# Attention's one-hots and products with one operand in PSUM, and the neighbour sum added to 128 columns that begin at its first node

## The chip, the cores and the metric

The kernel runs on one core of one Trainium2 chip. The metric is the device time of one execution in microseconds (us); the median of three runs before the change is 2952.67 us. The engines are named as in the profile: PE (TensorE) with its weight loads PEld, DVE (VectorE), ACT (ScalarE), POOL (GpSimd) and SP (SyncE, which issues DMAs).

## The reference

Two graph layers over 3750 nodes and 120000 edges, each followed by a residual sum and a layer norm over 256 features.

```python
x = _layernorm(x + _L0_gnn_ref(x, ..., src, dst, edge_type_8), axis=-1)
x = _layernorm(x + _L1_gnn_ref(x, ..., src, dst), axis=-1)
# L0, attention over the edges, 4 heads of 64, 8 relations
feat_all = jnp.einsum('ni,rhid->rnhd', inputs, conv_weights)
e = jax.nn.leaky_relu(el + er, negative_slope=LEAKY_SLOPE)
m = jax.ops.segment_max(e, edge_dst, num_segments=N_NODES)
ex = jnp.exp(e - m[edge_dst])
h = jax.ops.segment_sum(alpha[..., None] * feat_src_e, edge_dst, num_segments=N_NODES)
# L1, normalized neighbour sum, then a mixture of 64 experts, top 2
m = jax.ops.segment_sum(h[src], dst, num_segments=n) * jax.lax.rsqrt(deg_in)[:, None]
x = (m @ W_gc + b_gc) + (feats @ W_res + b_res)
y = x + _moe_ff(x, Wg, bg, w1, b1, w2, b2)
```

The edges are sorted by destination.

## The kernel before

The stages follow each other: `setup_phase` (records of the edges), `table_phase` (features of all nodes and relations, stored to DRAM), `attention_phase`, `norm_phase`, `conv_phase` (the neighbour sum), `moe_phase`, `output_phase`.

**Attention.** The edges are cut into blocks of 128, a block for each destination tile that it touches; 24 blocks make a chunk, there are 44 chunks, and a chunk has 6 groups of 4 blocks of one destination tile. Two chunks are in flight, in the buffers `gat` 0 and 1. The order on each engine is written out by hand in a function `chunk`, and one loop holds it on each engine:

- POOL gathers the features of each block's sources from DRAM, one indirect DMA a block (L681). It waits for the indices of the chunk (`idx_ready`) and, before blocks 0, 8 and 16, for matmuls of the chunk two before (`mm_done`, L679). SP waits for each of the 24 landings and then signals the chunk once (L692, L693).
- DVE makes one-hots of the destination inside its tile (`one_hot`, L791), two of the six groups a chunk early. `edge_er` (L797 to L806) selects the destination's part of the score, with one operand in PSUM in L801. `scores` (L814, waiting for the gathered rows) and `scans` (L831 to L833) and the first part of `chunk` give the maximum per destination by scans over 96 rows. `scale` (L844) multiplies three of four blocks of a group by `ex`, ACT the fourth (L714). `add` (L854) adds a group's sum from PSUM to the accumulator.
- PE turns the one-hots (`turn`, L958) into `pt`, which has two banks of PSUM; ACT copies them out (`copy`, L702) and widens the unturned ones (L706); `pick_er` (L968) multiplies. `stay_warm` (L992) is 12, 4 and 8 matmuls with no use of the result. L1016 turns the carries for DVE's scan L889. `sums` (L1000) are the matmuls that sum the scaled rows of a group.
- ACT takes the exponential into `ex` (L742), which releases DVE's products, then makes the indices of the chunk after next (L719), then takes it into the `gat` columns (L745).

```python
if n >= 2:
    pe.wait_ge(copied, NGR * k + n - 1)
...
act.wait_ge(exin_ready, k + 1)
a.activation(ex[:, :, :], exin[:, :, :], ACT.Exp).then_inc(ex_ready, 1)
```

**Neighbour sum.** 44 tiles of 128 virtual nodes, 8 steps (q) each. POOL and ACT widen the keys and sources (L1358, L1360, L1441), DVE compares them with an iota in PSUM (L1383, L1385), PE builds an adjacency (L1491, 8 matmuls a step) and multiplies it with the node features (L1501, 30 a tile). At q = 3 PE combines the tile before (`combine`, L1512: two f32 matmuls, which the profile shows as four passes) with a one-hot `comb` of the virtual node's place (DVE, `comb_hot`, L1391, at q = 1), and DVE adds the result to the transposed accumulator (`add`, L1406, at q = 7). The combine is 256 columns wide, the two tiles of 128 nodes that begin with the tile of the virtual tile's first node; `C.vt0` holds that tile's number and `C.vcol` each virtual node's column. Both come from `setup_phase` (L307 to L324).

Of the kernel before, what the change touches and what calls it, by code (L numbers as in the profile page):

```python
# [5 lines left out]
ALU = mybir.AluOpType  # L6
# [78 lines left out]
def setup_phase(nc, C, D):  # L85

    ctx, sems = ExitStack(), []
    with ctx:
# [47 lines left out]
        node = sb("node_of_vnode", [P, VT])  # L136
        nodei = sb("node_i", [1, VT], I32)
        vt0 = sb("vt0_f", [1, VT])
# [89 lines left out]
        def _(dve):  # L228
# [15 lines left out]
            for j, e in enumerate((P - 1, 0)):  # L244
# [64 lines left out]
                                          vid[:, :].rearrange("p (c j) -> p j c", j=2), ALU.mult, ALU.add))  # L309
            c.link(v.tensor_copy(nodei[:, :], node[0:1, :]))  # L310
            c.link(v.tensor_scalar(C.vt0[:, :], nodei[:, :], 7, None, ALU.arith_shift_right))
            c.link(v.tensor_copy(vt0[:, :], C.vt0[:, :]))
            dve.sem_inc(vt0_ready, 1)
# [8 lines left out]
            dve.wait_ge(vt0_spread, 1)  # L322
            c.link(v.scalar_tensor_tensor(C.vcol[:, :], pcount[:, 256:256 + VT], -float(P), node[:, :],
                                          ALU.mult, ALU.add))  # L324
# [251 lines left out]
def attention_phase(nc, C, D):  # L576
# [7 lines left out]
    with ctx:  # L584
# [36 lines left out]
        exin = sb("exin", [P, H, CH])  # L621
        pt = ctx.enter_context(nc.psum_tensor("pt", [P, 2, 1024], BF16))
        per = ctx.enter_context(nc.psum_tensor("per", [P, 2, 512], F32))
        psd = ctx.enter_context(nc.psum_tensor("psd", [P, 512], F32))
        prow = ctx.enter_context(nc.psum_tensor("prow2", [P, 512], F32))
        pacc = ctx.enter_context(nc.psum_tensor("pacc", [P, 2, 512], F32))
# [23 lines left out]
        exin_ready = sem("exin_ready")  # L650
        ex_ready = sem("ex_ready")
        scaled = sem("scaled")
        mm_done = sem("mm_done")
# [42 lines left out]
        def _(act):  # L696
            a = nc.scalar

            def copy(k, u, n):

                act.wait_ge(turned, NGR * k + n + 1)
                a.activation(hott[:, G * n:G * n + G, :], pt[:, n % 2, 0:G * P].rearrange("p (b e) -> p b e", e=P),  # L702
                             ACT.Copy).then_inc(copied, 1)

                a.activation(hot[u][:, G * n:G * n + G, :], hotb[:, G * n:G * n + G, :], ACT.Copy  # L706
                             ).then_inc(hot_long, 1)
# [23 lines left out]
            def chunk(k, u, more, more2):  # L731
                if more:
                    act.wait_ge(er_ready, k + 1)
                    copy(k + 1, 1 - u, 0)
                    copy(k + 1, 1 - u, 1)
                act.wait_ge(fac_ready, k + 1)
                a.activation(fac[:, 1, :], fac[:, 0, :], ACT.Exp).then_inc(facm_ready, 1)
                if more:
                    copy(k + 1, 1 - u, 2)
                    copy(k + 1, 1 - u, 3)  # L740
                act.wait_ge(exin_ready, k + 1)
                a.activation(ex[:, :, :], exin[:, :, :], ACT.Exp).then_inc(ex_ready, 1)  # L742
                if more2:
                    indices(k + 2, u)
                a.activation(gat[u][:, :, F:FW].rearrange("p b h -> p h b"), exin[:, :, :], ACT.Exp)  # L745
                act.wait_ge(ex_ready, k + 1)
                for n in range(NGR):
                    scale(u, n)
                    if more and n < 2:
                        copy(k + 1, 1 - u, n + 4)  # L750
                if more:
                    start(k + 1)

            indices(0, 0)
            indices(1, 1)
# [12 lines left out]
        def _(dve):  # L768
# [19 lines left out]
            def one_hot(k, n):  # L788

                dve.wait_ge(hot_long, NGR * k + n + 1)  # L790
                v.tensor_tensor(hotb[:, G * n:G * n + G, :], col(part(C.locf, k, G * n, G), P),  # L791
                                across(C.iota[:, :], G), ALU.is_equal).then_inc(hot_ready, 1)

# [43 lines left out]
            def chunk(k, u, more, more2):  # L837
                c = Chain(dve, ch2, k * N2)

                def scale(n):  # L840

                    b, m = G * n, G - 1
                    gv = gat[u][:, b:b + m, 0:F].rearrange("p b (h d) -> p b h d", h=H)
                    v.tensor_tensor(gv, gv, ex[:, :, b:b + m].rearrange("p h (b o) -> p b h o", o=1)  # L844
                                    .to_broadcast([P, m, H, HD]), ALU.mult).then_inc(scaled, 1)
# [83 lines left out]
                add(NGR - 1)  # L929

            for n in range(NGR):
                one_hot(0, n)
# [14 lines left out]
        def _(pe):  # L947
# [4 lines left out]
            def turn(k, n):  # L952

                pe.wait_ge(hot_ready, NGR * k + n + 1)
                if n >= 2:
                    pe.wait_ge(copied, NGR * k + n - 1)
                for j in range(G):
                    last = t_.transpose(pt[:, n % 2, j * P:(j + 1) * P], hotb[:, G * n + j, :], identb[:, :])  # L958
                last.then_inc(turned, 1)
# [334 lines left out]
def conv_phase(nc, C, D):  # L1294

    ctx, sems = ExitStack(), []
    with ctx:
# [3 lines left out]
        def sem(name):  # L1301
# [8 lines left out]
        identb = sb("identb0", [P, P], BF16)  # L1310
        iof = sb("iota_2p", [P, 2 * P])
        lowx = [sb(f"low_wide{u}", [P, Q, P], BF16) for u in range(GQ)]
# [5 lines left out]
        vout = [sb(f"vout{u}", [P, F]) for u in range(2)]  # L1318
        comb = [sb(f"comb{u}", [P, 2 * P]) for u in range(2)]
        pb = ctx.enter_context(nc.psum_tensor("p_adj", [P, NBK, 512], F32))  # L1320
# [21 lines left out]
        acct = C.acc[:, :, :].rearrange("p a b -> p (a b)")[:, 0:2 * (NT + 1) * P].rearrange(  # L1342
            "p (c t n) -> p c t n", c=2, n=P)

# [4 lines left out]
        def _(g):  # L1349
            g.iota(iob[:, :], [[0, P]], base=0, channel_multiplier=1,  # L1350
                   allow_small_or_imprecise_dtypes=True).then_inc(consts, 1)
            g.iota(iof[:, :], [[1, 2 * P]], base=0, channel_multiplier=0,
                   allow_small_or_imprecise_dtypes=True).then_inc(consts, 1)
# [22 lines left out]
        def _(dve):  # L1376
# [11 lines left out]
            def comb_hot(k, u):  # L1388

                dve.wait_ge(comb_done, k + 1)  # L1390
                v.tensor_scalar(comb[u][:, :], iof[:, :], cut(C.vcol, k, 1), None, ALU.is_equal  # L1391
                                ).then_inc(comb_ready, 1)
# [7 lines left out]
            def add(k, u):  # L1400

                t = dve.value_load(cut(C.vt0, k, 1), min_val=0, max_val=NT - 1)
                dve.wait_ge(comb_done, k + 3)
                dve.wait_ge(acc_added, k + 2)
                rows = acct[:, :, bass.ds(t, 2), :]
                v.tensor_tensor(rows, rows, pc[:, :].rearrange("p (c t n) -> p c t n", c=2, t=2), ALU.add  # L1406
                                ).then_inc(acc_added, 1)
# [13 lines left out]
            dve.sem_inc(vout_ready, 2)  # L1421
            dve.wait_ge(consts, 2)
            v.tensor_copy(identb[:, :], C.ident[:, :]).then_inc(ident_ready, 1)
# [59 lines left out]
        def _(pe):  # L1483
# [22 lines left out]
            def combine(k, u):  # L1506
# [4 lines left out]
                for j in range(2):  # L1511
                    last = t_.matmul(pc[:, j * 2 * P:(j + 1) * 2 * P], vout[u][:, j * P:(j + 1) * P], comb[u][:, :],  # L1512
                                     start=True, stop=True)
# [12 lines left out]
            pe.sem_inc(comb_done, 2)  # L1526
            pe.wait_ge(consts, 2)
            pe.wait_ge(ident_ready, 1)
# [829 lines left out]
```

## Time and profile before

| | us |
|---|---|
| runs | 2948.44, 2955.05, 2952.67 (median 2952.67) |
| the profiled execution, its own time | 2948.13 |
| its span, first to last instruction | 2946.4 |
| PE busy | 2354.3 (80%) |
| PEld busy | 1776.4 (60%) |
| DVE busy | 1887.8 (64%) |
| ACT busy | 1249.3 (42%) |
| POOL busy | 1725.8 (59%) |
| mean granted TensorE clock | 0.874 |

The shares are averages over stages with different limits; what bounds a stage is read from its own rows. A row of the groups by line gives the line, engine, operation, tiles written and read, shapes and count, then the busy time, the mean of one in ns, the idle time of the engine just before, and what ended most of it. An f32 matmul stands as two rows.

### The profile page before, as it was taken

Reading aid. Unit: us, or ns where it says so; the run is one execution under the profiler, and the core shown is the slowest. Engines: PE = TensorE matmul, PEld = TensorE weight load, DVE = VectorE, ACT = ScalarE, POOL = GpSimd, SP = SyncE. Lnnn points to the kernel's source line nnn. Section 1 sums busy time; section 2 is a strip of 40 time slices with the busy share of each in tenths; the row PEclk is TensorE's granted clock in tenths of the full one; section 3 lists DMA queues with packets and bytes.
Section 4 is the critical chain, followed back from the end, with each engine's and each line's share of the span. In section 5 each row is a group of like instructions: output and inputs, shape, how many; then the busy total and the mean of one; then the engine's idle time right before and its main releaser. Section 6 shows DMA issues by size and latency. Waiting matters only on the chain. (4 is left out here: it accounts for less than half of the span.)

```text
span 2946.4 us, 55727 instructions
## 1 busy us (share of the span) xinstructions
PE 2354.3 (80%) x16134; PEld 1776.4 (60%) x16135; DVE 1887.8 (64%) x4082; ACT 1249.3 (42%) x3147; POOL 1725.8 (59%) x1936
## 2 busy tenths in 40 slices
PE   2899767887887887887887872599999949999882
PEld 1455456676676676666666662366565529988632
DVE  6777566666666666666666665899998443221247
ACT  0233334444453443444444441888888213222202
POOL 1000277777777777777777756599997263323260
PEclk9899878888898888888888886699999979999855
DMA  6243333333333333333333321000000219999631
GB/s 211 108 159 155 140 94 101 100 102 102 101 101 101 103 99 100 103 100 101 102 100 103 101 70 51 1 0 0 0 0 0 88 37 309 336 331 327 221 91 52
DMA packets 166706, 331.60 MB, mean 113 GB/s; under 512 B 27961, under 2 KB 110150, under 8 KB 162566
## 3 DMA queue, kind: packets, MB, share of 16 engines
q0 software_dynamic: 61488, 165.33, 20.5%
q1 hardware_dynamic: 84582, 146.34, 14.5%
q10 hardware_dynamic: 20592, 19.41, 1.9%
q8 instruction: 19, 0.31, 0.0%
q14 instruction: 25, 0.20, 0.0%
HBM read 268.42 MB, written 62.56 MB: 112 GB/s over the span
## 5 line engine op out<-in xcount | busy, mean ns | idle before, releaser
L681 POOL DMA_INDIRECT gat<-feature_table,gidx x1056 | 1073.9, 1017 | 627.6 <-ACT gidx L719 307.4
L1000 PE MATMUL pacc<-gat,hot 128*128 128x261 f32 x2112 | 591.1, 438 | 2.6 <-DVE gat L844 1.8
L1000 PEld LDWEIGHTS pacc<-gat,hot 128*128 128x128 f32 x2112 | 452.3, 222 | 86.9 <-DVE gat L844 2.1
L1501 PE MATMUL p_dense<-h_parts,adj 128*128 128x512 f16 x1320 | 343.7, 381 | 0.0
L968 PE MATMUL per<-er,hott 128*128 x2112 | 277.0, 277 | 26.0 <-ACT hott L702 26.0
L968 PEld LDWEIGHTS per<-er,hott 128*128 128x128 f32 x2112 | 267.9, 197 | 37.6 <-issue 33.6
L714 ACT ACTIVATE gat<-gat,ex 128x64 f32<-128x64 f32 x1056 | 264.4, 334 | 0.0
L844 DVE TENSOR_TENSOR gat<-gat,ex 128x768 f32<-128x768 f32 x264 | 250.8, 964 | 1.9 <-ACT ex L742 0.3
L854 DVE TENSOR_TENSOR acc<-acc,pacc 128x261 f32 x264 | 111.7, 423 | 201.6 <-PE pacc L1000 157.7
L1383 DVE TENSOR_TENSOR hot_low<-low_wide,iota_in_psum 128x1024 bf16<-128x1024 bf16 x352 | 237.4, 674 | 1.5 <-PE iota_in_psum L1529 0.4
L1358 POOL COPY key_wide<-step_key 128x480 bf16 (+1 forms) x352 | 198.0, 582 | 39.8 <-PE p_adj L1491 39.8
L549 PE MATMUL pfeat<-conv_w,xt 128*128 128x512 f32 x480 | 220.5, 603 | 0.7 <-DVE xt L508 0.6
L977 PE MATMUL psd<-ident,scores 128*96 128x128 f32 x44 | 19.6, 445 | 252.1 <-DVE scores L820 252.1
L1451 ACT ACTIVATE adj<-p_adj 128x480 f16<-128x480 f32 x352 | 191.4, 573 | 38.1 <-PE p_adj L1491 35.8
L702 ACT ACTIVATE hott<-pt 128x512 f32<-128x512 bf16 x264 | 155.4, 589 | 118.6 <-PE pt L958 118.5
L1758 ACT ACTIVATE h<-pmg,b1t 128x128 f32<-128x128 f32 x352 | 100.6, 368 | 242.0 <-PE pmg L2054 242.0
L1441 ACT ACTIVATE low_wide<-step_low 128x1024 bf16 (+1 forms) x176 | 186.2, 1060 | 3.8 <-PEq L82 3.8
L2054 PE MATMUL pmg<-xbt,w 128*128 128x128 f32 x1408 | 176.1, 279 | 12.1 <-DVE xbt L1933 11.9
L1360 POOL COPY low_wide<-step_low 128x1024 bf16 (+1 forms) x176 | 184.7, 1049 | 0.0
L1491 PEld LDWEIGHTS p_adj<-hot_key,hot_low 128*128 128x128 bf16 x2816 | 130.3, 98 | 88.5 <-DVE hot_key L1385 11.2
L2054 PEld LDWEIGHTS pmg<-xbt,w 128*128 128x128 f32 x1408 | 168.6, 194 | 17.4 <-DVE xbt L1933 15.9
L724 ACT ACTIVATE sdrows<-psd 96x256 f32<-96x256 f32 x44 | 16.7, 381 | 377.5 <-PE psd L978 377.5
(404 smaller groups left out, 4092.4 us busy)
## 6 DMA issues: line engine op xcount, KB each, us to landing
w<-in_L_gnn_w SPq DMA_DIRECT2D x176, 512.0 KB, 5.6
feature_table<-trow SPq DMA_DIRECT2D x30, 1040.0 KB
gat<-feature_table,gidx POOLq DMA_INDIRECT x1056, 2.8
expert_rows<-yb ACTq DMA_DIRECT2D x88, 128.0 KB, 5.2
expert_rows<-zero_row ACTq DMA_DIRECT2D x15, 512.0 KB
token_rows<-x SPq DMA_DIRECT2D x6, 640.0 KB, 3.4
x_sb<-in_x SPq DMA_DIRECT2D x1, 3712.0 KB
out<-x_sb SPq DMA_DIRECT2D x5, 640.0 KB
```

The lines of the kernel that those rows point to most:

```text
L549: last = nc.tensor.matmul(pfeat[:, q, :], xt[u][:, k, :], w[:, k, q * 512:(q + 1) * 512], start=(k == 0), stop=(k == 1))
L681: g.indirect_dma_start(gat[u][:, b, 0:FW], None, D.tab.rearrange("n (r f) -> (n r) f", f=FW), bass.IndirectOffsetOnAxis(ap=gidx[u][:, b:b ...
L714: last = a.activation(row, row, ACT.Copy, scale=ex[:, h, j:j + 1])
L844: v.tensor_tensor(gv, gv, ex[:, :, b:b + m].rearrange("p h (b o) -> p b h o", o=1) .to_broadcast([P, m, H, HD]), ALU.mult).then_inc(scaled, 1)
L968: last = t_.matmul(per[:, j // 16, (j % 16) * R * H:(j % 16 + 1) * R * H], hott[:, j, :], C.er[:, bass.ds(t, 1), :].rearrange("p o r -> p ...
L1000: last = t_.matmul(pacc[:, n % 2, 0:GW], hot[u][:, G * n + j, :], gat[u][:, G * n + j, 0:GW], start=(j == 0), stop=(j == G - 1))
L1358: g.tensor_copy(keyx[slot][:, :, :], col(cut(C.key, Q * n, Q), KEY)).then_inc(key_wide, 1)
L1383: v.tensor_tensor(hotlow[q % NBK][:, :, :], lowx[q][:, :, :], across(iop[:, 0:P], Q), ALU.is_equal)
L1441: a.activation(lowx[slot][:, :, :], col(cut(C.low, Q * n, Q), P), ACT.Copy).then_inc(low_wide, 1)
L1451: a.activation(adj[u][:, :, QV * q:QV * q + QV], pb[:, q % NBK, 0:Q * KEY].rearrange("p (v h) -> p h v", h=NHI), ACT.Copy).then_inc(adj_re ...
L1501: last = t_.matmul(pd[:, u, :], adj[u][:, hi, :], C.hp[:, hi, :, :].rearrange("p k f -> p (k f)"), start=(hi == 0), stop=(hi == NHI - 1))
L2054: last = t_.matmul(pm[:, u % 2, j * P:(j + 1) * P], w1[u][:, q, j * P:(j + 1) * P], ext[u][:, q, :], start=(q == 0), stop=(q == 1))
```

## The change

In `setup_phase` the first node of a virtual tile, not its tile's number, is stored and spread over the partitions. In `conv_phase` the combine, its one-hot and its sum are 128 columns wide and begin at that node; the accumulator is addressed by node. The iota of 256 columns is gone; the one of 128 in `C.iota` is used. In `attention_phase` `pt` has one bank, the freed bank takes a copy of the iota that ACT makes once at the start, and the one-hots read that. ACT takes a further exponential, into columns 400 to 495 of the bank of `psd`, before the one that releases DVE, and DVE's products read it there; ACT's own products still read `ex`.

```diff
 # setup_phase
-            c.link(v.tensor_copy(nodei[:, :], node[0:1, :]))
-            c.link(v.tensor_scalar(C.vt0[:, :], nodei[:, :], 7, None, ALU.arith_shift_right))
-            c.link(v.tensor_copy(vt0[:, :], C.vt0[:, :]))
+            v.tensor_copy(C.vt0[:, :], node[0:1, :])
+            c.link(v.tensor_copy(vt0[:, :], node[0:1, :]))
...
-            c.link(v.scalar_tensor_tensor(C.vcol[:, :], pcount[:, 256:256 + VT], -float(P), node[:, :],
+            c.link(v.scalar_tensor_tensor(C.vcol[:, :], pcount[:, 256:256 + VT], -1.0, node[:, :],
 # attention_phase
-        pt = ctx.enter_context(nc.psum_tensor("pt", [P, 2, 1024], BF16))
+        pt = ctx.enter_context(nc.psum_tensor("pt", [P, 1024], BF16))
+        piota = ctx.enter_context(nc.psum_tensor("iota_psum", [P, 512], F32))
...
+        pex = psd[:, 400:400 + ROWS].rearrange("p (h b) -> p h b", h=H)
...
-                a.activation(hott[:, G * n:G * n + G, :], pt[:, n % 2, 0:G * P].rearrange("p (b e) -> p b e", e=P),
+                a.activation(hott[:, G * n:G * n + G, :], pt[:, 0:G * P].rearrange("p (b e) -> p b e", e=P),
...
                 act.wait_ge(exin_ready, k + 1)
+                a.activation(pex, exin[:, :, :], ACT.Exp)
                 a.activation(ex[:, :, :], exin[:, :, :], ACT.Exp).then_inc(ex_ready, 1)
...
+            a.activation(piota[:, 0:P], C.iota[:, :], ACT.Copy).then_inc(piota_ready, 1)
             indices(0, 0)
...
                 v.tensor_tensor(hotb[:, G * n:G * n + G, :], col(part(C.locf, k, G * n, G), P),
-                                across(C.iota[:, :], G), ALU.is_equal).then_inc(hot_ready, 1)
+                                across(piota[:, 0:P], G), ALU.is_equal).then_inc(hot_ready, 1)
...
-                    v.tensor_tensor(gv, gv, ex[:, :, b:b + m].rearrange("p h (b o) -> p b h o", o=1)
+                    v.tensor_tensor(gv, gv, pex[:, :, b:b + m].rearrange("p h (b o) -> p b h o", o=1)
...
+            dve.wait_ge(piota_ready, 1)
             for n in range(NGR):
                 one_hot(0, n)
...
-                if n >= 2:
-                    pe.wait_ge(copied, NGR * k + n - 1)
+                if n >= 1:
+                    pe.wait_ge(copied, NGR * k + n)
                 for j in range(G):
-                    last = t_.transpose(pt[:, n % 2, j * P:(j + 1) * P], hotb[:, G * n + j, :], identb[:, :])
+                    last = t_.transpose(pt[:, j * P:(j + 1) * P], hotb[:, G * n + j, :], identb[:, :])
 # conv_phase
-            "p (c t n) -> p c t n", c=2, n=P)
+            "p (c n) -> p c n", c=2)
...
-            g.iota(iof[:, :], [[1, 2 * P]], base=0, channel_multiplier=0,
-                   allow_small_or_imprecise_dtypes=True).then_inc(consts, 1)
...
-                v.tensor_scalar(comb[u][:, :], iof[:, :], cut(C.vcol, k, 1), None, ALU.is_equal
+                v.tensor_scalar(comb[u][:, :], C.iota[:, :], cut(C.vcol, k, 1), None, ALU.is_equal
...
-                t = dve.value_load(cut(C.vt0, k, 1), min_val=0, max_val=NT - 1)
+                at = dve.value_load(cut(C.vt0, k, 1), min_val=0, max_val=NT * P)
...
-                rows = acct[:, :, bass.ds(t, 2), :]
-                v.tensor_tensor(rows, rows, pc[:, :].rearrange("p (c t n) -> p c t n", c=2, t=2), ALU.add
+                rows = acct[:, :, bass.ds(at, P)]
+                v.tensor_tensor(rows, rows, pc[:, 0:2 * P].rearrange("p (c n) -> p c n", c=2), ALU.add
...
-                    last = t_.matmul(pc[:, j * 2 * P:(j + 1) * 2 * P], vout[u][:, j * P:(j + 1) * P], comb[u][:, :],
+                    last = t_.matmul(pc[:, j * P:(j + 1) * P], vout[u][:, j * P:(j + 1) * P], comb[u][:, :],
```

`comb` is 128 columns wide instead of 256, and DVE and PE wait for one constant of POOL instead of two at the stage's start.

## Rows read from the trace of the kernel before

**Rows 1.** Busy time of each engine in two stretches, with count; clock, DMA share, GB/s.
```profile
400.00:1740.00 1340.00, 1083.98 (x6946) 914.30 (x6947) 902.28 (x2119) 586.90 (x1798) 1029.31 (x1019) 0.88 0.38 101
1890.00:2240.00 350.00, 350.00 (x3748) 210.20 (x3746) 336.21 (x725) 311.96 (x497) 316.30 (x458) 1.00 0.00 0
```
The columns after the length are PE, PEld, DVE, ACT and POOL.

**Rows 2.** Groups by line in the stretch 400 to 1740 us.
```profile
L681 POOL DMA_INDIRECT gat<-feature_table,gidx x1019 | 1030.0, 1011 | 310.7 <-issue 293.3 <-PE pacc L1000 15.9 <-ACT gidx L719 1.5
```

**Rows 3.** Waits, 400 to 1740 us: total us, times, longest.
```profile
POOL gat L681 <- issue: 293.3, 962, 0.3
DVE scores L815 <- SPq L693: 132.8, 41, 4.3
```

**Rows 4.** The gather, whole run: min/median/max ns, first and last start.
```profile
L681 POOL DMA_INDIRECT gat<-feature_table,gidx x1056: 952/957/7856, 348.2 to 1742.9; - x176
```

**Rows 5.** Timeline in attention: start us, duration us, engine, line.
```profile
909.27 0.69 DVE L791 TENSOR_TENSOR hotb<-locf,iota 128x512 bf16<-128x512 f32 x1
909.57 1.23 POOL L681 DMA_INDIRECT gat<-feature_table,gidx  x1 [0.30 <-issue]
...
916.96 1.15 DVE L801 TENSOR_TENSOR ertmp<-per,tmask 128x512 f32<-128x512 f32 x2
917.41 0.96 POOL L681 DMA_INDIRECT gat<-feature_table,gidx  x1 [0.31 <-issue]
...
919.59 0.95 DVE L844 TENSOR_TENSOR gat<-gat,ex 128x768 f32<-128x768 f32 x1
919.93 1.44 POOL L681 DMA_INDIRECT gat<-feature_table,gidx  x1 [0.30 <-issue]
```

**Rows 6.** Timeline at the start of the next stage.
```profile
1785.79 8.16 DVE L1258 TENSOR_TENSOR acc<-acc,rden 128x7680 f32<-128x7680 f32 x1
1786.33 8.44 POOL L1167 DMA_INDIRECT steprec<-edge_keys,bidx  x1 [0.30 <-issue]
```

**Rows 7.** Groups by line and shape on DVE, whole run.
```profile
L791 DVE TENSOR_TENSOR hotb<-locf,iota 128x512 bf16<-128x512 f32 x264 | 176.3, 682 | 0.4 <-DVE idle_in L783 0.2
L854 DVE TENSOR_TENSOR acc<-acc,pacc 128x261 f32 x264 | 111.7, 423 | 201.6 <-PE pacc L1000 157.7 <-DVE hotfirst L824 21.9 <-issue 21.8
L801 DVE TENSOR_TENSOR ertmp<-per,tmask 128x512 f32<-128x512 f32 x44 | 30.4, 691 | 15.6 <-PE per L968 10.4
L815 DVE TENSOR_TENSOR scores<-gat,ersel 128x96 f32<-128x96 f32 x44 | 14.3, 324 | 141.1 <-SPq L693 141.1
```

**Rows 8.** Timeline of one chunk: PE and ACT around the turns, ACT's Exp.
```profile
899.91 0.62 PE L958 MATMUL pt<-identb,hotb 128*128 128x128 bf16 x8
900.42 0.60 ACT L702 ACTIVATE hott<-pt 128x512 f32<-128x512 bf16 x1
901.43 0.59 ACT L702 ACTIVATE hott<-pt 128x512 f32<-128x512 bf16 x1
...
906.45 0.60 ACT L702 ACTIVATE hott<-pt 128x512 f32<-128x512 bf16 x1 [2.38 <-PE pt L958]
907.70 0.40 PE L958 MATMUL pt<-identb,hotb 128*128 128x128 bf16 x4
...
909.36 0.28 ACT L742 ACTIVATE ex<-exin 128x96 f32<-128x96 f32 x1
```

**Rows 9.** Timeline of PE in the neighbour sum: a combine, its follower, the next combine.
```profile
2044.75 1.03 PE L1512 MATMUL p_comb<-comb,vout 128*128 128x256 f32 x4
2045.61 0.39 PE L1491 MATMUL p_adj<-hot_key,hot_low 128*128 128x60 bf16 x8
...
2053.91 0.59 PE L1512 MATMUL p_comb<-comb,vout 128*128 128x256 f32 x2
```

**Rows 10.** Timeline of PE in the expert stage: f32 passes of 128 columns.
```profile
2502.44 1.95 PE L2054 MATMUL pmg<-xbt,w 128*128 128x128 f32 x16
```

**Rows 11.** The neighbour sum's one-hot (min/median/max ns), and PE in the first tile.
```profile
L1391 DVE TENSOR_SCALAR comb<-iota_2p,vcol x44: 348/580/5786, 1878.7 to 2275.5; 128x256 f32<-128x256 f32 x44
...
1885.49 0.58 PE L1491 MATMUL p_adj<-hot_key,hot_low 128*128 128x60 bf16 x8 [3.77 <-DVE hot_key L1385]
```

More of the change, by code:

```diff
@@ L136, in setup_phase @@
         node = sb("node_of_vnode", [P, VT])
-        nodei = sb("node_i", [1, VT], I32)
         vt0 = sb("vt0_f", [1, VT])
@@ L651, in attention_phase @@
         ex_ready = sem("ex_ready")
+        piota_ready = sem("iota_in_psum")
         scaled = sem("scaled")
@@ L1310, in conv_phase @@
         identb = sb("identb0", [P, P], BF16)
-        iof = sb("iota_2p", [P, 2 * P])
         lowx = [sb(f"low_wide{u}", [P, Q, P], BF16) for u in range(GQ)]
@@ L1318, in conv_phase @@
         vout = [sb(f"vout{u}", [P, F]) for u in range(2)]
-        comb = [sb(f"comb{u}", [P, 2 * P]) for u in range(2)]
+        comb = [sb(f"comb{u}", [P, P]) for u in range(2)]
         pb = ctx.enter_context(nc.psum_tensor("p_adj", [P, NBK, 512], F32))
@@ L1421, in _ @@
             dve.sem_inc(vout_ready, 2)
-            dve.wait_ge(consts, 2)
+            dve.wait_ge(consts, 1)
             v.tensor_copy(identb[:, :], C.ident[:, :]).then_inc(ident_ready, 1)
@@ L1526, in _ @@
             pe.sem_inc(comb_done, 2)
-            pe.wait_ge(consts, 2)
+            pe.wait_ge(consts, 1)
             pe.wait_ge(ident_ready, 1)
```

## Prediction

> **What bounds the kernel now.** I read the stage table first [rows 1]. Attention (400 to 1740 us) keeps no engine full: TensorE is busy for 1084 of 1340 us, POOL for 1029. The neighbour sum (1890 to 2240 us) keeps TensorE busy for 350.00 of 350.00 us at a granted clock of 1.00 (the 2.4 GHz level). So the neighbour sum is bound by TensorE, and attention needs the next views.
>
> In attention the groups by line show POOL's gather, L681: 1019 gathers, 1030.0 us busy and 310.7 us idle, together the whole 1340 us [rows 2]. The waits say what the idle time is [rows 3]: 962 times "issue", 0.3 us at the longest; of the rest 15.9 us stand at the matmul's semaphore. POOL waits for almost nobody; DVE's scores wait 132.8 us, 41 times, for the gathered rows. A chunk has 24 gathers, 1340 / 1019 x 24 = 31.56 us; DVE's chain from one chunk's scores to the next takes about 31.56 - 132.8 / 42 = 28.4 us and then stands. **Attention is bound by POOL issuing gathers.**
>
> A gather takes 957 ns in the median but 1011 in the mean [rows 2, 4]. The timeline shows what stretches it [rows 5]. The gather of 917.41 begins under L801, which has one operand in PSUM, and takes 0.96. The gather of 919.93 begins inside L844, which reads two SBUF tensors until 920.54, and takes 1.44. The gather of 909.57 begins inside the one-hot L791 (two SBUF tensors, until 909.96) and takes 1.23, about 0.83 beyond the end of L791. The clearest case is later [rows 6]: a gather of the next stage that begins in an 8.16 us product of two SBUF tensors takes 8.44. So a gather that starts under a DVE operation with two SBUF tensors waits for its end; under one with an operand in PSUM it does not.
>
> **Attention, part by part.** (1) One-hots and products take one operand from PSUM. The 1019 gathers of the stretch cost 1011 - 957 = 54 ns too much each, 55.0 us, the upper end of the gain. The unchanged small DVE operations on two SBUF tensors may still meet the start of a gather, and no row prices where they will lie then: between nothing and one met in full in each chunk, 44 x 0.324 = 14 us by L815, the largest of those on 96 elements [rows 7]. They are short against the 1.26 us between two starts, so I stay near the lower end and keep 4 us. Gain: **51.0 us**, on the path, since POOL is the path.
>
> The operations themselves keep their length: L801 with 512 elements and a PSUM operand takes 691 ns, L791 with 512 from SBUF 682 [rows 7]. I take 0 to +9 ns each, 12 a chunk, 0.1 us on DVE, inside its wait.
>
> The Trainium skill, VectorE: DVE Perf Modes, section on the TRN2 errata, speaks against the change: a fixed 120 cycles with a PSUM source, 58 with SBUF. 
>
> (2) The second Exp, into PSUM, stands ahead of the one that releases DVE. Its nearest row is L742, the same Exp into SBUF, 0.28 us [rows 8]. Between nothing and twice that I take 0.28 a chunk, in DVE's chain, hidden by its wait of 3.2 us; without that cover 44 x 0.28 = 12 us.
>
> (3) One transpose bank instead of two: each turn after the first now waits for ACT's copy of the one ahead. It bites at the chunk's start [rows 8]: turns 0 and 1 ran together from 899.91, the copy of 0 ended at 901.02. Turn 1 moves behind that (0.3 us); the second copy begins at 901.43 anyhow, behind `hot`. Behind it on PE the `per` matmuls, the 12 fillers and L1016 slide by about 0.3, and DVE's scan L889, which waits for L1016, with them. Turn 3 began at 907.70, 0.65 after the copy of 2 was over (906.45 + 0.60); turn 5 waits for a copy that the `pick_er` behind it awaits anyway. So 0.3 us a chunk, hidden; uncovered 13 us. Chain after: 28.4 + 0.1 + 0.3 + 0.3 = 29.1; POOL after: 24 x 1.26 = 30.2 (1.26 is 0.957 and the issue gap of 0.30). DVE still waits, about 1.1 us.
>
> (4) Start and tail. The copy of the iota into PSUM is ahead of the first indices on ACT, so the first gather comes 0.3 later (an ACT operation, nearest row L742); DVE's new wait for it ends long before the first one-hot. In the last chunk no gather covers the Exp: 0.3. Together **+0.6 us**.
>
> **Neighbour sum.** Two combines lie 9.16 us apart [rows 9]; there are 44. The four passes of a combine, 128 x 256, hold PE from 2044.75 to 2045.61, 0.86 us. Four passes of 128 columns, with the same 128 x 128 f32 weights to load, cost between half of that, 0.43, and four of L2054's at its full share, 4 x 1.95 / 16 = 0.49, where the last one's drain is counted in [rows 10]. I take 0.44, near the half, as the drain of a long row counts once. Saved 0.42 each, **18.5 us**; at 0.49, 16.3.
>
> Would another engine become the bound? DVE is busy 336 of 350, POOL 316, ACT 312 [rows 1], or 8.80, 8.28 and 8.16 of 9.16 us. The change shortens DVE's add by 0.26 (512 f32 elements take L791 682 ns, 261 take L854 423 [rows 7]), and the one-hot by something, so 8.5. PE falls to 8.74 and stays the bound. The add after the last combine is 0.26 shorter; the dropped iota lets the stage begin earlier and setup has one conversion fewer in its chain, each between nothing and one operation of L815's length, 0.32, taken at half: together **0.6 us**. The first one-hot waited 5.79 us among POOL's copies and starved PE for 3.77 [rows 11]; it may again, so no gain, at most 4.
>
> **The sum.** 51.0 - 0.6 + 18.5 + 0.6 = 69.5 us. The profiled execution took 2948.13 us (span 2946.4); the median of the runs is 2952.67, 0.15% above. 2948.1 - 69.5 = **2878.6 us**.
>
> **Rivals.** A, the forecast: 0.82. Its own range: 55.0, 18.5, 4 and 0.9 gained and nothing lost give 2870; 14 us of leftover stretch and 0.49 a combine give 2948.1 - 41 - 16.3 + 0.6 = 2891.
>
> B, 0.10: DVE's chain becomes the bound. Each 1 us beyond 30.2 costs 43. For it: a margin of 1.1 us in the mean is thin, as the granted clock of 0.88 there is a mean of two levels [rows 1] and chunks at the lower one take longer. Against it: gathers run ahead, so single late chunks cost nothing. At 30.8 us a chunk attention gains 0.75 x 43 = 32: 2948 - 32 - 19 = 2897; at 30.9, 2901.
>
> C, 0.04: an operand in PSUM does not free POOL, because what holds a gather is DVE's write or its length. For it: rows 5 hold one gather only under a PSUM operand. Against it: L801 runs 1.15 us there in two pieces and that gather takes 0.96. Then the neighbour sum alone gains: 2948 - 19 = 2929. The Trainium skill, SBUF — State Buffer, section "SBUF: two separate sides", has the two engines lock a shared port pair, and two SBUF inputs lock it only against a GpSimd operation that reads SBUF; were a gather not one, C would be the outcome, but the 8.44 of rows 6 shows that it is held.
>
> D, 0.04, slower: the neighbour one-hot (L1391) is starved in every tile as in the first [rows 11]. POOL is idle there for 0.88 us a tile (9.16 - 8.28), and a faster PE takes 0.42 of it, so copies run nearer to back to back. At 5.2 us more a tile, less DVE's slack of 0.25 and the 0.42: 44 x 4.5 = 200, so 2948 - 52 + 200 = 3096. It turns to slower from about 1.9 us a tile. Against it: after the first the median is 580 ns.
>
> **Numbers.** Faster by over 0.2% (5.9 us, about what a measurement of this kernel can tell from no change): A, B and C, less 0.01 for what no case names, 0.95; same 0.01; slower 0.04. The range takes all of A and of B, and below A the scatter of the runs shown (2948 to 2955, so some 3 us): 2867 to 2901.
>
> **What would show it.** L681's mean falls to about 960 ns with the median at 957; the wait of the scores shrinks to 1 to 2 us a chunk; a chunk takes 30.3 us. Combines lie 8.74 us apart, PE still full. Wrong would be: gathers still of 1.2 to 1.4 us under L844; no wait before the scores; one-hots of L1391 of several us; L791 or L844 longer by tens of ns.

## The result, and the profile after

The kernel with the change takes 2901.02 us (median of 4 runs, 2896.49 to 2908.93), the one before 2951.24 beside it: a ratio of 0.9832, 95% interval 0.9807 to 0.9857, faster by 50 us. The forecast was 2878.6; the result lies at the upper edge of the range, 2901, and is the outcome that rival B priced. The profiled execution is the slowest of the four, 2908.93 us (span 2907.3), 39.2 below that of before. Of these, 19.7 lie in the neighbour sum (from POOL's first instruction there to its first of the next stage 423.3 us before, 403.6 after), and 19.1 lie ahead of the last gather's start (1742.87 us before, 1723.82 after). So the neighbour sum gave what was forecast. Attention gave 19.1 of the 50.4 us forecast for it (51.0 less 0.6) in this run; by the medians, 50 us in all, it gave some 30.

The stage table of the kernel after (the columns as in [rows 1]):

```profile
400.00:1740.00 1340.00, 1176.88 (x7011) 977.21 (x7010) 911.73 (x2149) 601.46 (x1844) 981.56 (x1022) 0.85 0.38 102
1890.00:2200.00 310.00, 310.00 (x3478) 186.53 (x3477) 299.60 (x676) 286.04 (x462) 293.22 (x427) 1.00 0.00 0
```

In the neighbour sum TensorE is full as before. In attention POOL's work has shrunk as it should (982 us, 1029 before), but TensorE is busy for 1177 us where it was for 1084, with hardly more work (7011 matmul rows, 6946 before), at a granted clock of 0.85 instead of 0.88. The group of the gather, 400 to 1700 us, answers to [rows 2]:

```profile
L682 POOL DMA_INDIRECT gat<-feature_table,gidx x1003 | 963.3, 960 | 337.6 <-issue 289.4 <-PE pacc L1004 46.4 <-ACT gidx L720 1.8
```

A gather takes 960 ns in the mean instead of 1011: the stretch by DVE is gone. But POOL now waits 46.4 us for matmuls, 15.9 before. The waits of that stretch (total us, times, longest) answer to [rows 3]:

```profile
PE psd L981 <- DVE scores L823: 91.3, 41, 2.5
DVE fwd L892 <- PE psd L1020: 78.5, 42, 4.2
DVE exin L899 <- PE psd L1034: 62.0, 42, 2.9
POOL gat L682 <- PE pacc L1004: 46.4, 47, 5.5
PE pt L962 <- ACT hott L703: 34.0, 41, 0.9
```

The row of before that named attention's bound from DVE's side, the scores waiting for gathered rows (132.8 us), is not there at all. DVE waits for TensorE instead, twice a chunk: for the carries (L892; 10.5 us, 11 times, before) and for the turned maximum (L899; 37.9 us before). POOL is no longer the bound; the loop DVE, TensorE, ACT is. The new wait of turn 1 (L962) adds up to 34.0 us.

The timeline of TensorE at the start of a chunk of the kernel after answers to [rows 8]; the second fence, its line for `pick_er`'s table index, shows the load of the register on TensorE's queue (count: min/median/max ns, first and last start):

```profile
741.61 0.40 PE L962 MATMUL pt<-identb,hotb 128*128 128x128 bf16 x4
742.82 0.38 PE L962 MATMUL pt<-identb,hotb 128*128 128x128 bf16 x4 [0.81 <-ACT hott L703]
743.79 2.01 PE L972 MATMUL per<-er,hott 128*128 x16 [0.58 <-issue]
```

```profile
L968 PEldq TENSOR_LOAD <-tpi x264: 298/302/488, 362.4 to 1718.7; - x132
L968 PEldq FUSED_REGOPS  x516: 46/151/165, 363.0 to 1719.0; - x172
```

Before, the first product (L968 there) came 1.24 us after turn 0 (at 901.15, after the 899.91 of [rows 8]); now it comes 2.18 us after it. Over the 43 chunks the medians are 1.23 and 2.21. Turn 1 waits for the copy, and behind turn 1 stands the load of `pick_er`'s register, 0.30 us and two register operations, which ran under the wait for the copy as long as turn 1 did not wait. Nothing else is left on TensorE to hide it: the last wait is for "issue".

What a longer chain does is seen chunk by chunk. From one start of the scores to the next, with the columns of the stage table:

```profile
675.99:705.90 29.91, 26.15 (x163) 21.73 (x163) 21.23 (x51) 13.99 (x43) 22.80 (x24) 0.89 0.39 105
705.90:734.45 28.55, 24.59 (x163) 20.75 (x163) 21.47 (x52) 14.03 (x43) 21.55 (x24) 0.94 0.39 105
734.45:772.09 37.64, 34.14 (x163) 27.98 (x163) 20.89 (x51) 14.10 (x43) 24.70 (x26) 0.68 0.34 92
772.09:802.12 30.03, 26.07 (x163) 21.66 (x163) 21.29 (x51) 14.03 (x43) 22.84 (x24) 0.89 0.39 105
...
890.50:925.13 34.63, 30.86 (x163) 25.52 (x163) 21.64 (x52) 14.14 (x43) 25.26 (x27) 0.75 0.37 102
```

Each chunk has the same 163 matmul rows. Where the granted clock is 0.94 in the mean, a chunk takes 28.55 us; at 0.89, 30; at 0.75, 34.6; at 0.68, 37.6. Of 43 chunks 12 take more than 33.5, and the mean is 31.12 where 30.3 was forecast. What follows a long chunk does not make up for it: the one of 34.63 is followed by 29.9 and 28.5. Two chunks side by side on TensorE, the short one first:

```profile
721.47 1.00 PE L972 MATMUL per<-er,hott 128*128 x8
...
726.67 2.01 PE L1004 MATMUL pacc<-gat,hot 128*128 128x261 f32 x8
...
755.48 1.86 PE L972 MATMUL per<-er,hott 128*128 x8
...
757.15 3.83 PE L1004 MATMUL pacc<-gat,hot 128*128 128x261 f32 x8
```

The same products take 1.00 and 1.86 us, the same sums 2.01 and 3.83: in the long chunk the granted clock is 0.50 from 750 to 765 us, the lower of the two levels (1.2 GHz). This low stretch begins at the matmuls of `stay_warm`, at about 746 us, and lasts until about 766; the last six us of the chunk run mostly at the higher level again (0.93). POOL's next gather then waits 5.50 us for the sums.

### The profile page after: what moved, and what is told of

It reads as the page before. It is cut to its first block and busy times, and to the rows that moved or that the text cites. A ratio compares the mean times of both kernels' runs of the same rounds, so it can differ in the third digit from the quotient of the medians.

```text
span 2907.3 us, 55815 instructions
## 1 busy us (share of the span) xinstructions
PE 2414.9 (83%) x16134; PEld 1816.8 (62%) x16135; DVE 1871.2 (64%) x4081; ACT 1258.0 (43%) x3192; POOL 1673.0 (58%) x1935
## 5 line engine op out<-in xcount | busy, mean ns | idle before, releaser
L682 POOL DMA_INDIRECT gat<-feature_table,gidx x1056 | 1021.6, 967 | 659.8 <-ACT gidx L720 308.2
L1004 PE MATMUL pacc<-gat,hot 128*128 128x261 f32 x2112 | 601.3, 443 | 7.8 <-issue 5.7
L972 PE MATMUL per<-er,hott 128*128 x2112 | 295.0, 290 | 25.9 <-issue 14.0
L972 PEld LDWEIGHTS per<-er,hott 128*128 128x128 f32 x2112 | 288.1, 211 | 36.4 <-issue 33.5
L847 DVE TENSOR_TENSOR gat<-gat,psd 128x768 f32<-128x768 f32 x264 | 246.7, 948 | 2.0 <-ACT ex L744 0.5
L996 PE MATMUL pacc<-idle_in,identb 128*128 128x248 bf16 x1056 | 183.8, 334 | 0.0
L1942 DVE COPY yb<-pwg 128x256 f32<-128x256 f32 x88 | 37.4, 425 | 216.8 <-PE pwg L2064 216.8
```

Source lines behind the costliest of these rows:

```text
L682: g.indirect_dma_start(gat[u][:, b, 0:FW], None, D.tab.rearrange("n (r f) -> (n r) f", f=FW), bass.IndirectOffsetOnAxis(ap=gidx[u][:, b:b ...
L847: v.tensor_tensor(gv, gv, pex[:, :, b:b + m].rearrange("p h (b o) -> p b h o", o=1) .to_broadcast([P, m, H, HD]), ALU.mult).then_inc(scale ...
L972: last = t_.matmul(per[:, j // 16, (j % 16) * R * H:(j % 16 + 1) * R * H], hott[:, j, :], C.er[:, bass.ds(t, 1), :].rearrange("p o r -> p ...
L1004: last = t_.matmul(pacc[:, n % 2, 0:GW], hot[u][:, G * n + j, :], gat[u][:, G * n + j, 0:GW], start=(j == 0), stop=(j == G - 1))
```

## The experiments

All ratios are against the kernel before on the same chip, whose median beside the experiments was 2949.22 to 2952.52 us. "The chunk" is the mean time from scores to scores over 43 chunks of the profiled run. Four kernels ran first (e1, e3, e4, e5), then four (e6 to e9), then two.

| label | us, median | ratio and interval | chunk, us | chunks over 33.5 |
|---|---|---|---|---|
| before | 2951.24 | | 31.58 | 0 |
| after | 2901.02 | 0.9832 [0.9807, 0.9857] | 31.12 | 12 |
| e1_sum_only | 2927.4 | 0.9913 [0.9897, 0.993] | 31.81 | 2 |
| e3_no_fillers | 2891.06 | 0.9795 [0.9779, 0.9812] | 30.72 | 0 |
| e4_exp_first | 2907.5 | 0.9848 [0.9831, 0.9864] | 31.15 | 11 |
| e5_products_only | 2897.31 | 0.9819 [0.9802, 0.9835] | 30.85 | 1 |
| e6_onehots_only | 2919.54 | 0.9898 [0.9881, 0.9915] | 31.44 | 8 |
| e7_single_bank | 2953.62 | 1.0011 [0.9989, 1.0034] | 31.79 | 4 |
| e8_two_banks | 2878.5 | 0.9761 [0.9745, 0.9778] | 30.38 | 0 |
| e9_load_ahead | 2875.84 | 0.9754 [0.9738, 0.977] | 30.33 | 1 |
| e10_load_late | 2912.49 | 0.9852 [0.9827, 0.9877] | 31.30 | 12 |
| e11_ahead_no_fillers | 2889.38 | 0.9791 [0.9777, 0.9804] | 30.69 | 0 |

**The neighbour sum alone.** The kernel after with `attention_phase` taken from the kernel before.

```diff
-        pt = ctx.enter_context(nc.psum_tensor("pt", [P, 1024], BF16))
+        pt = ctx.enter_context(nc.psum_tensor("pt", [P, 2, 1024], BF16))
...
-                                across(piota[:, 0:P], G), ALU.is_equal).then_inc(hot_ready, 1)
+                                across(C.iota[:, :], G), ALU.is_equal).then_inc(hot_ready, 1)
...
-                    v.tensor_tensor(gv, gv, pex[:, :, b:b + m]
+                    v.tensor_tensor(gv, gv, ex[:, :, b:b + m]
```

> The neighbour sum and setup as changed, attention as before. Theory (the sum gains what its combine sheds, apart from attention): combines 8.74 us apart, about 19 us under the kernel before, some 2931 us. Rival (the sum's gain rests on what attention leaves behind, as the clock at its start): over 2936 us. Either way this gives attention's share of the changed kernel's 50 us as the rest, some 30 us.

It saves 23.7 us in the median, as the first of the two expectations had it. The waits of its attention, 400 to 1700 us, are those of before: the scores still stand at the gathers.

```profile
DVE scores L813 <- SPq L691: 127.5, 37, 4.2
```

The profiled run is the slowest of its four (2939.04), so its chunk of 31.81 says little. The neighbour sum is worth about 20 to 24 us, and the rest of the change some 26 to 30.

**Only the products, only the one-hots.** First, two transpose banks and one-hots from SBUF, with DVE's products from PSUM; then the reverse, one bank and one-hots from PSUM, with the products from `ex` and the second Exp left out.

```diff
 # e5_products_only
-        pt = ctx.enter_context(nc.psum_tensor("pt", [P, 1024], BF16))
-        piota = ctx.enter_context(nc.psum_tensor("iota_psum", [P, 512], F32))
+        pt = ctx.enter_context(nc.psum_tensor("pt", [P, 2, 1024], BF16))
...
-                                across(piota[:, 0:P], G), ALU.is_equal).then_inc(hot_ready, 1)
+                                across(C.iota[:, :], G), ALU.is_equal).then_inc(hot_ready, 1)
...
-                if n >= 1:
-                    pe.wait_ge(copied, NGR * k + n)
+                if n >= 2:
+                    pe.wait_ge(copied, NGR * k + n - 1)
```

```diff
 # e6_onehots_only
-                a.activation(pex, exin[:, :, :], ACT.Exp)
...
-                    v.tensor_tensor(gv, gv, pex[:, :, b:b + m]
+                    v.tensor_tensor(gv, gv, ex[:, :, b:b + m]
```

> The changed kernel with two transpose banks again and the one-hots comparing with the iota in SBUF; the products still read the Exp from PSUM. If the single bank is what lengthened the chain: DVE's wait for the carries (78.5 us in the changed kernel) falls to some 15, chunks shorten by 0.5 to 1.5 us where the chain is the bound, 2870 to 2885, less 10 to 20 us of gathers that the one-hots stretch if gathers are then the bound. If the chain is bound by the clock: 2895 to 2910.

> The changed kernel without the second Exp: the products read it from SBUF again, the one-hots still the iota in PSUM, one transpose bank. Products stretch gathers again (by some 30 us in all, as the one-hots left 26 in the kernel with products alone). If the single bank makes the chain the bound by itself: scores without a wait in most chunks, 2900 to 2912 us. If it needs the second Exp too: scores wait again, gathers the bound at 30.9 us a chunk, 2893 to 2900.

The gather's group in each, 400 to 1740 us, first with the products in PSUM:

```profile
L680 POOL DMA_INDIRECT gat<-feature_table,gidx x1022 | 1001.9, 980 | 311.3 <-issue 304.6 <-PE pacc L1000 6.7
```

and then with the one-hots in PSUM:

```profile
L682 POOL DMA_INDIRECT gat<-feature_table,gidx x1022 | 1014.1, 992 | 325.3 <-issue 292.8 <-PE pacc L1003 30.4 <-ACT gidx L720 2.1
```

From 1011 ns [rows 2] the products take off 31 and the one-hots 19, together 50; the whole change takes off 51. So the two halves of the cure add up. But their times don't go with them: the first kernel, with a smaller cure than the whole change, is as fast (2897.31), with chunks of nearly one length at the pace of the gathers, and the second has 8 long chunks. What sets them apart besides the gathers is the transpose bank (and the second Exp, which only the first has). The time of the first fits both its expectations, once the stretched gathers are counted; its wait for the carries, 3.8 us in all, decides for the first of them, the bank. The time of the second is above both of its ranges, and its scores still wait for gathers, 20 times and 35.5 us.

**One bank, nothing else.** The first experiment's kernel with one transpose bank.

```diff
-        pt = ctx.enter_context(nc.psum_tensor("pt", [P, 2, 1024], BF16))
+        pt = ctx.enter_context(nc.psum_tensor("pt", [P, 1024], BF16))
...
-                if n >= 2:
-                    pe.wait_ge(copied, NGR * k + n - 1)
+                if n >= 1:
+                    pe.wait_ge(copied, NGR * k + n)
```

> The kernel with the changed sum and attention as before, but for one transpose bank in place of two; no operand in PSUM, no second Exp. To be set against the kernel with the changed sum alone, 2927 us. If the bank costs what the prediction put (0.3 us a chunk) or about 1 us (turn 1 and a register load behind it come out of their cover): hidden by the wait of 3.2 us, 2924 to 2931. If PE's lost rest makes its low-clock stretches longer: over 2935.

The one bank costs 26 us (2953.62 against 2927.4), even where the gathers are as slow as before. It was expected at 2924 to 2931 with its delay hidden, and over 2935 with longer stretches at the low clock. Its runs scatter widely (2934.81 to 2964.11 in 10 runs), and the profiled one, 2936.09, is near the fast end: its chunk is no longer than that of the first experiment (31.79 and 31.81), so no trace shows where the 26 us of the medians lie. The waits, 400 to 1700 us:

```profile
DVE fwd L887 <- PE psd L1014: 70.7, 41, 4.2
DVE scores L813 <- SPq L691: 67.5, 33, 3.0
```

The wait for the carries is of the size of the one after, 78.5 us, and it has taken its time from the wait for gathers. So that wait comes with the bank, not with the operands in PSUM.

**Two banks, and all the rest of the change.** The iota's copy goes into free columns of `per`'s second bank.

```diff
-        pt = ctx.enter_context(nc.psum_tensor("pt", [P, 1024], BF16))
-        piota = ctx.enter_context(nc.psum_tensor("iota_psum", [P, 512], F32))
+        pt = ctx.enter_context(nc.psum_tensor("pt", [P, 2, 1024], BF16))
...
+        piota = per[:, 1, 256:256 + P]
...
-                if n >= 1:
-                    pe.wait_ge(copied, NGR * k + n)
+                if n >= 2:
+                    pe.wait_ge(copied, NGR * k + n - 1)
```

> The changed kernel with two transpose banks: the iota lies in the free columns 256 to 383 of the second bank of per, which PE writes only between the sixth one-hot of a chunk and its own reading. One-hots and products both with an operand in PSUM, second Exp kept. If the single bank is the step that spoiled attention: gathers the bound in every chunk, 30.3 us a chunk, scores wait about 1.8, 2874 to 2882 us, the forecast of the change. If the chain is the bound for another reason: 2895 or more.

It takes 2878.5 us, 70.7 below the kernel before (2949.22 beside it): the gain that the prediction's sum gave to the whole change. TensorE at the start of a chunk, and the waits of 400 to 1700 us:

```profile
911.67 0.62 PE L962 MATMUL pt<-identb,hotb 128*128 128x128 bf16 x8
912.87 2.07 PE L972 MATMUL per<-er,hott 128*128 x16 [0.58 <-ACT hott L703]
```

```profile
DVE scores L818 <- SPq L694: 64.9, 33, 2.7
DVE fwd L892 <- PE psd L1020: 15.5, 13, 3.3
POOL gat L682 <- PE pacc L1004: 9.8, 32, 0.3
```

The first product comes 1.20 us after turn 0, DVE waits for gathers again, POOL waits for nobody to speak of. The chunks:

```profile
661.95:695.35 33.40, 30.70 (x163) 25.52 (x163) 20.90 (x50) 13.97 (x43) 25.47 (x27) 0.74 0.39 106
695.35:723.00 27.65, 24.53 (x163) 20.80 (x163) 21.41 (x51) 13.91 (x43) 20.95 (x23) 0.94 0.39 104
723.00:753.31 30.31, 24.53 (x163) 20.82 (x163) 21.06 (x51) 13.86 (x43) 23.00 (x25) 0.91 0.39 105
753.31:783.64 30.33, 24.80 (x163) 21.03 (x163) 21.20 (x50) 13.91 (x43) 23.02 (x25) 0.89 0.39 106
783.64:813.99 30.35, 25.02 (x163) 21.19 (x163) 21.20 (x51) 13.87 (x43) 23.04 (x25) 0.89 0.39 106
```

Nearly all are of 30.3 us, 24 gathers of 0.96 and the gap between. Low stretches come here too: five of the 43 chunks take 33.4 us (the table's limit of 33.5 leaves them out), four of them at a clock of 0.74 and the first at 0.63. But they come at every tenth chunk, and each is paid back at once by one of 27.4 to 27.7, so that the two take 61.0 us together, little more than two at the pace of the gathers. In the kernel after they are more frequent, longer (34.2 to 37.7), and not paid back.

**Which part of the one bank costs.** With one bank, the register load can be put between the two turns, where turn 1 waits anyway. And with two banks, it can be put behind the wait for the copy, so that it is exposed and turn 1 does not wait. (`tile_of` is the register load, taken out of `pick_er`.)

```diff
 # e9_load_ahead, one bank
                     turn(k + 1, 0)
+                    t = tile_of(k + 1, 0)
                     turn(k + 1, 1)
                     pe.wait_ge(ers_ready, k + 2)
-                    pick_er(k + 1, 0)
+                    pick_er(k + 1, 0, t)
```

```diff
 # e10_load_late, two banks; in pick_er
+                if n == 0:
+                    pe.wait_ge(copied, NGR * k + n + 1)
                 at = k * CH + G * n
                 t = pe.value_load(
```

> The changed kernel, single bank, with the register load of the first pick_er of a chunk put ahead of turn 1, so that it runs while PE waits for the copy, as it did before the change. If this load, exposed behind turn 1, is a part of the chain: the first per matmul comes 0.4 to 0.6 us earlier after turn 0, DVE's wait for the carries falls by 20 to 25 us in all, and the time by up to that, 2880 to 2893. If the clock rules: the same as the changed kernel, 2897 to 2907.

> Two transpose banks as before the change, so turn 1 does not wait for the copy; but the register load of the chunk's first pick_er stands behind its wait for copy 0 and is exposed (some 0.45 us a chunk, 0.30 for the load and 0.15 for what uses the register). If the load and the turn each lengthen the chain and add up to what the change lost: first product 1.6 to 1.8 us after turn 0, DVE's wait for the scans' carries stays some 15 to 30 us in 400:1700, chunk 30.3 to 30.4, 2875 to 2882 us, as with the load ahead and one bank. Rival, that the exposed load alone tips the chain: scores stop waiting for gathers, carries wait over 60 us, chunks of 34 us and more, 2890 to 2902 us.

With the load ahead, one bank costs nothing: 2875.84 us, the fastest kernel of the study, the same as two banks within the spread (0.9754 against 0.9761). Its TensorE at the start of a chunk, and its waits:

```profile
942.10 0.40 PE L962 MATMUL pt<-identb,hotb 128*128 128x128 bf16 x4
943.35 0.38 PE L962 MATMUL pt<-identb,hotb 128*128 128x128 bf16 x4 [0.85 <-ACT hott L703]
943.67 1.98 PE L976 MATMUL per<-er,hott 128*128 x16
```

```profile
DVE scores L818 <- SPq L694: 66.2, 41, 2.7
PE pt L962 <- ACT hott L703: 34.8, 42, 0.9
DVE fwd L892 <- PE psd L1025: 25.5, 35, 3.6
```

Turn 1 waits as long as after (34.8 us against 34.0), but the product is there 1.57 us after turn 0, and DVE's wait for the carries is 25.5 us, not 78.5. That is 53 us less where I had expected 20 to 25, and a time below the 2880 to 2893 expected. The late load with two banks, the other way round, brings the loss back without turn 1's wait:

```profile
953.39 0.62 PE L962 MATMUL pt<-identb,hotb 128*128 128x128 bf16 x8
955.49 1.99 PE L974 MATMUL per<-er,hott 128*128 x16 [1.48 <-ACT hott L703]
```

I had expected 1.6 to 1.8 us; the exposed load costs more than its own row, 2.10 against 1.20, and that was enough: 2912.49 us, beyond even the 2890 to 2902 of the rival that the load alone tips the chain. It differs from the kernel with two banks by the load's place alone, and is slower by 27 us by the two ratios and 34 by the two medians. In its chunks both kinds stand side by side:

```profile
782.80:813.25 30.45, 25.88 (x163) 21.62 (x163) 20.99 (x50) 13.87 (x43) 23.14 (x25) 0.89 0.39 105
813.25:850.98 37.73, 33.95 (x163) 28.00 (x163) 21.13 (x51) 14.02 (x43) 25.36 (x27) 0.68 0.35 95
850.98:888.48 37.50, 33.96 (x163) 28.00 (x163) 21.36 (x51) 13.98 (x43) 23.04 (x24) 0.68 0.32 85
888.48:915.73 27.25, 22.91 (x163) 19.48 (x163) 21.36 (x52) 13.91 (x43) 20.68 (x22) 1.00 0.39 104
```

The delay does not make every chunk longer. Many keep the pace of the gathers, at 30.4; some fall to a clock of 0.68 and take 37.5, and a shorter one at 1.00 gives only 3 us back. So the four kernels with the whole cure and the matmuls without use order themselves by the time from turn 0 to the first product (medians over 43 chunks 1.23, 1.55, 2.10 and 2.21 us): 1.20 and 1.57 us give chunks of 30.38 and 30.33, 2.10 and 2.18 give 31.30 and 31.12. The step lies between 1.57 and 2.10.

**No matmuls without use.** `stay_warm` with 0 in place of 12, 4 and 8, once in the kernel after and once with the load ahead.

```diff
-                stay_warm(12)
+                stay_warm(0)
...
-                stay_warm(4)
+                stay_warm(0)
...
-                stay_warm(8)
+                stay_warm(0)
```

> The changed kernel without the 24 filler matmuls of a chunk (stay_warm is 0 three times). Theory 1 (attention is now bound by the chain through PE and DVE, and PE, which no longer stands 5 us a chunk, spends more of it at the lower clock): fewer low stretches, chunks of 30 to 31 us each, gathers the bound again, 2875 to 2885 us. Theory 2 (the added Exp and the single bank lengthen the chain, the clock does not matter): the fillers stood ahead of the carries, so the chain falls by 1 to 2 us a chunk only in part on the path, 2880 to 2895, with low stretches as before. Theory 3 (the fillers are what holds the clock up): the low stretches grow, over 2905 us.

> One bank, the load between the two turns, and no matmuls without use in the chunk. If POOL's issue of gathers is the bound once the load is ahead, removing the fillers gives nothing: 2874 to 2880 us, scores still wait for gathers over 50 us in 400:1700, and the granted clock there is lower than 0.85. Rival, that PE's chain still sets part of it: 2862 to 2872 us. Rival, that the lower clock lengthens the chain past POOL: 2882 to 2892 us.

In the kernel after, it is faster without them, 2891.06 us, though the granted clock falls; with the load ahead it is slower, 2889.38 against 2875.84. The two come to the same, and so do their chunks, 30.72 and 30.69, none above 31.1. The second came out as its rival had it, that the lower clock lengthens the chain past POOL; the first as none of its three theories in full, since the long chunks went and the gathers are still not the bound. The stage table of the second, 400 to 1700 us, and a wait of the same stretch:

```profile
400.00:1700.00 1300.00, 1131.78 (x5884) 948.24 (x5883) 900.48 (x2110) 593.55 (x1823) 983.93 (x1020) 0.78 0.39 104
```

```profile
DVE scores L818 <- SPq L694: 0.9, 1, 0.9
```

At a steady 0.78 the scores don't wait for gathers: the loop is the bound at 30.7 us, and where the register load stands no longer matters. The clock alone does not make the long chunks, as they need the fillers too; and the fillers pay, by 11 us (the two ratios) to 13.5 (the two medians), only as long as the loop has room.

**DVE released by the first Exp.** The Exp into PSUM signals DVE's products, the one into SBUF follows with a semaphore of its own for ACT.

```diff
-                a.activation(pex, exin[:, :, :], ACT.Exp)
-                a.activation(ex[:, :, :], exin[:, :, :], ACT.Exp).then_inc(ex_ready, 1)
+                a.activation(pex, exin[:, :, :], ACT.Exp).then_inc(ex_ready, 1)
+                a.activation(ex[:, :, :], exin[:, :, :], ACT.Exp).then_inc(exs_ready, 1)
...
-                act.wait_ge(ex_ready, k + 1)
+                act.wait_ge(exs_ready, k + 1)
```

> The changed kernel, but the Exp into PSUM releases DVE, and the one into SBUF, which ACT alone reads, comes behind it with a semaphore of its own. If the chain is the bound in every chunk: 44 x 0.2 = 8 us less, about 2893. If the gathers are the bound in most: no change, 2901. If a shorter chain only makes PE denser and its clock lower: no change or slower.

It gives no gain: 2907.5 us, 11 long chunks. The second Exp, though it stands in the chain, is not what tips it.

## Why the prediction was right in its direction and wrong in its size

- **The bound before, and the cure** (part 1): right. The gathers fell to 960 ns, 3 above the median, where 4 us over the stage were left to the small operations. The two halves are shown apart, 31 and 19 ns.
- **The operations' length** (part 1): right, and on the short side. The products (line 847) and the one-hots (line 794) in the groups of 400 to 1700 us, against 682 for the one-hot [rows 7] and 0.95 us for the product [rows 5]:

```profile
L847 DVE TENSOR_TENSOR gat<-gat,psd 128x768 f32<-128x768 f32 x252 | 235.5, 948 | 1.5
L794 DVE TENSOR_TENSOR hotb<-locf,iota_psum 128x512 bf16<-128x512 f32 x248 | 164.4, 676 | 0.3
```

  The one-hot went from 682 to 676 ns. By the Trainium skill, VectorE: DVE Perf Modes, section on the TRN2 errata, 65 ns more were estimated; the trace does not agree for these operations (682 and 676 ns). Of rival C: the Trainium skill, SBUF — State Buffer, section "SBUF: two separate sides", has a DVE operation with two SBUF inputs lock the shared port pair against a GpSimd operation that reads SBUF. The trace agrees: with one input in PSUM the gathers fell to 960 ns.
- **The second Exp** (part 2): sized at 0.28 and hidden; releasing DVE by the first of the two gained nothing (e4_exp_first).
- **The transpose bank** (part 3): **the step that failed.** The prediction moved turn 1 behind the copy, "0.3 us a chunk, hidden". The move is 0.94 us (2.18 instead of 1.24), since the prediction followed the turn and not what stands behind it on TensorE's queue: the load of `pick_er`'s register, until then under the wait for the copy. And the cover did not hold. With a chain of 29.1 us and a margin of 1.1 in the mean, the prediction weighed rival B and held against it that gathers run ahead, so that single late chunks cost nothing. With two banks that holds, 33.4 us being paid back by 27.6; with the longer chain it does not: 12 of 43 chunks are late by 4 to 7 us and from 400 to 1700 us the scores never wait for a gather. B is what happened, the loop and not POOL sets the pace: 31.12 us a chunk in the profiled run, and about 30.9 by the medians (an estimate: 31.58 less some 30 us over 43 chunks). With the bank's cost taken away, by two banks or by the load's place, the rest of the sum comes out (2878.5 and 2875.84 us).
- **Neighbour sum**: right. Two combines lie 8.75 us apart (forecast 8.74), as TensorE's timeline shows, and the stage gave 19.7 us (forecast 19.1). Rival D did not come: after the first tile, which is starved as before, the one-hot takes 282 ns in the median (second fence, that line's count and ns min/median/max).

```profile
1877.31 0.61 PE L1513 MATMUL p_comb<-comb,vout 128*128 128x128 f32 x4
...
1886.06 0.61 PE L1513 MATMUL p_comb<-comb,vout 128*128 128x128 f32 x4
```

```profile
L1392 DVE TENSOR_SCALAR comb<-iota,vcol x44: 279/282/5715, 1858.6 to 2236.7; 128x128 f32<-128x128 f32 x44
```

What stays open is why the stretches at the lower clock grow once the loop has no rest. Before, TensorE waited for the scores for 224.8 us of that stretch, 41 times; after, for 91.3 us, and long stretches at the lower level fall on its products and sums. That the one brings the other is argued, not shown. Other runs go with it: this wait is 163 and 165 us with two banks and with the load ahead, 91 to 130 us in the four kernels with 8 to 12 long chunks; but without the matmuls of `stay_warm` it is 94 and 95 us, and no chunk is long. That it takes both the delay and the fillers is shown. The wide scatter of the one-bank kernel with slow gathers is open too.

## What to carry to other kernels

When an edit puts a wait ahead of an instruction, look at everything behind it on that engine's queue, register loads too: what used to run under a later wait is exposed in full. A mean margin of 1 us in 30 is thin where a loop meets two clock levels: the kernel with two banks, whose scores wait 1.5 us a chunk, pays a slow chunk back, and with about 1 us more in the chain it does not. And before a buffer is given up for a gain elsewhere, look for other free space, or give the new wait something to hide.

## What had not been expected of the hardware

- A load of a register on TensorE's queue takes 0.30 us and stands in line with its matmuls. Exposed behind a semaphore, the load and what uses it put the first product off by 0.90 us (1.20 to 2.10), three times its own row.
- A delay of 0.6 us in a chunk of 30 (1.57 to 2.18, by the place of the register load alone) cost 23 us by the two ratios and 25 by the two medians, as 12 chunks of 43 took 34 to 38 us at a granted clock of 0.63 to 0.76.
- Taking 24 matmuls without use out of each chunk lowered the granted clock to 0.78 (from 0.85 and 0.89) and made the kernel 10 us faster with the register load in one place, and 11 to 13.5 us slower with it in the other.
